# A hidden bias taken as a maximum on VectorE instead of a matmul on TensorE, in a masked-attention stage

**Profile.** One profiled execution on the slowest core, in us unless ns is written; L12 is line 12 of the kernel. 1 busy time (PEld: TensorE's weight loads), 2 busy tenths in 40 slices (PEclk: granted clock), 3 DMA queues, 4 the chain that ended last, 5 costly groups with the idle time before them and its releaser, 6 DMA issues. The chain is left out here.

```text
span 3989.3 us, 88645 instructions
## 1 busy us (share of the span) xinstructions
PE 3574.6 (90%) x30931; PEld 3065.0 (77%) x30931; DVE 2496.3 (63%) x6703; ACT 2733.0 (69%) x6945; POOL 1580.2 (40%) x1904
## 2 busy tenths in 40 slices
PE   5999999999999847489999999999999977987989
PEld 4888888888888733378888888888888857987989
DVE  4566666666666549745555555555555546688866
ACT  6878788788888648356666666666666643387767
POOL 4667667667677613023333343333333320000000
PEclk8999999999999979899999999999999988998999
DMA  2011010010110021600110000000000014432333
GB/s 73 20 36 34 28 41 28 31 39 28 33 36 23 25 70 59 205 21 30 34 32 28 28 28 28 28 28 28 28 28 28 23 46 143 143 117 80 121 106 118
DMA packets 178714, 209.35 MB, mean 52 GB/s; under 512 B 13153, under 2 KB 151137, under 8 KB 178274
## 3 DMA queue, kind: packets, MB, share of 16 engines
q1 hardware_dynamic: 178274, 203.68, 15.9%
HBM read 133.37 MB, written 70.25 MB: 51 GB/s over the span
## 5 line engine op out<-in xcount | busy, mean ns | idle before, releaser
L1111 POOL TENSOR_TENSOR a_probs<-a_exps,a_inv_sums 128x512 f32<-128x512 f32 x512 | 536.4, 1048 | 804.0 <-DVE a_inv_sums L1084 799.5
L677 POOL TENSOR_TENSOR a_probs<-a_exps,a_inv_sums 128x512 f32<-128x512 f32 x512 | 542.8, 1065 | 382.6 <-DVE a_inv_sums L640 380.8
L989 ACT ACTIVATE a_exps<-a_ps_scores,a_minus_max 128x256 f32<-128x256 f32 x1024 | 481.1, 480 | 181.7 <-DVE a_minus_max L1067 181.7
L624 DVE CUSTOM_DVE_ANT_0 a_scores_masked<-a_ps_scores,a_minus_mask 128x256 f32<-128x256 f32 x1024 | 391.2, 419 | 337.8 <-PE a_ps_scores L411 245.3
L537 ACT ACTIVATE a_exps<-a_scores_masked,a_minus_max 128x256 f32<-128x256 f32 x1024 | 516.4, 511 | 58.2 <-DVE a_minus_max L624 57.2
L975 ACT COPY a_pT<-a_ps_pT 128x512 f32<-128x512 f32 x512 | 302.3, 590 | 293.6 <-PE a_ps_pT L930 286.8
L531 ACT COPY a_pT<-a_ps_pT 128x512 f32<-128x512 f32 x512 | 300.3, 587 | 140.7 <-PE a_ps_pT L448 137.6
L930 PE MATMUL a_ps_pT<-c_ident,a_probs 128*128 128x128 f32 x2048 | 324.1, 281 | 35.2 <-ACT a_pT L975 35.0
L1067 DVE TENSOR_REDUCE a_minus_max<-a_ps_scores 128x2 f32<-128x512 f32 x512 | 343.9, 675 | 4.1 <-PE a_ps_scores L895 3.0
L448 PE MATMUL a_ps_pT<-c_ident,a_probs 128*128 128x128 f32 x2048 | 324.8, 285 | 0.0
L930 PEld LDWEIGHTS a_ps_pT<-c_ident,a_probs 128*128 128x128 f32 x2048 | 224.2, 141 | 121.1 <-issue 84.9
(11 more groups left out here) (347 smaller groups left out, 12279.7 us busy)
## 6 DMA issues: line engine op xcount, KB each, us to landing
a_ctx<-in_ctx SPq DMA_DIRECT2D x64, 256.0 KB, 3.2
x<-a_x_new SPq DMA_DIRECT2D x64, 256.0 KB, 2.1
xn<-a_xn_new SPq DMA_DIRECT2D x64, 256.0 KB, 2.1
f1u_xT_hi<-xT_dram SPq DMA_DIRECT2D x64, 256.0 KB, 2.7
f1u_xT_lo<-xT_dram SPq DMA_DIRECT2D x64, 256.0 KB, 3.0
a_x<-in_x SPq DMA_DIRECT2D x32, 256.0 KB, 3.7
a_x_res<-in_x SPq DMA_DIRECT2D x32, 256.0 KB, 3.0
f0u_xn<-xn SPq DMA_DIRECT2D x16, 512.0 KB, 3.9
```

Of the source, the lines that this page charges most:

```text
L624: nc.vector.tensor_tensor_reduce(out=scores_masked[:, s % MB, qt, :], in0=ps_scores[s % SC][:, qt, :], in1=minus_mask[:, qt, :], scale=1.0 ...
L677: nc.gpsimd.tensor_tensor(probs[:, (STEPS * b.n + s - 1) % PB], exps[:, r % EB], inv_sums[:, r % SB, :].unsqueeze(2).broadcast_to([P, TT, S]),
L989: nc.scalar.activation(exps[:, s % EB, qt, :], ps_scores[s % SC][:, qt, :], ACT.Exp, bias=minus_max[:, s % SB, qt:qt + 1], scale=1.0, accu ...
L1111: nc.gpsimd.tensor_tensor(probs[:, r % PB], exps[:, r % EB], inv_sums[:, r % SB, :].unsqueeze(2).broadcast_to([P, TT, S]), ALU.mult).then_ ...
```

**Old kernel.**

- time, median of 3 runs: 3983.48 us (3979.08 to 3983.84)
- profiled execution, its own time: 3991.03 us
- its span: 3989.3 us
- first attention stage: from the start to about 1420 us
- batches in the window 500 to 1000 us: 12
- busy in 400 to 1200 us (800 us): PE 763.8, DVE 508.4, ACT 650.8, POOL 553.9 us
- granted TensorE clock in that window: 0.98 to 0.99 of full speed

**Computes.**

```
z = softmax(x Wq (ctx Wk)^T / sqrt(16) + mask) (ctx Wv)
x = layernorm(z @ Wd, g1, be1) + q
ff = relu(x @ W1 + b1) @ W2 + b2
return layernorm(ff + x, g2, be2)
```

**Modification.** H1 moves from bank 1 to bank 2. The bias matmul of each hidden tile goes. With m = W1's product without bias, the hidden value relu(m + b1) is max(m, -b1) + b1: VectorE takes max(m, -b1) with a bias column per tile, for the high part (one operation per tile, which ScalarE did in one for both) and the low part (again one per tile), and b1 @ W2 is added to b2 once, at setup, by eight matmuls on TensorE. The bias columns come from a transpose at setup. On ScalarE and VectorE, the copies of z now stand before the outlets of a slot.

```diff
-    granules = [(0, "H1", -2, 1), (1, "H2", -2, 0), (2, "H3", -2, 1), (3, "CT", 1, 2), (3, "Y", -2, 0), (4, "Y", -2, 0),
+    granules = [(0, "H1", -2, 2), (1, "H2", -2, 0), (2, "H3", -2, 1), (3, "CT", 1, 2), (3, "Y", -2, 0), (4, "Y", -2, 0),
...
-        b1_rows, ones = t.sb("b1_rows", [P, FF], F32R), t.sb("ones", [P, S], F32R)
+        b1_minus = t.sb("b1_minus", [P, FT])
...
+                @block.tensor
+                def _(pe):
+                    pe.wait_ge(b1_loaded, 16)
+                    pe.wait_ge(ident_done, 1)
+                    nc.tensor.transpose(ps_cols[:, 0:FT], b1_rows[:], ident[0:FT, 0:FT]).then_inc(b1_turned, 1)
+                    pe.wait_ge(b1_copied, 1)
+                    pe.wait_ge(loaded["W2"], 16)
+                    for k in range(FT):
+                        last = nc.tensor.matmul(ps_b[:, 0:D], b1_cols[:, k:k + 1].broadcast_to([P, P]), stage["W2"][:, k, :],
+                                                start=k == 0, stop=k == FT - 1)
+                    last.then_inc(b1_full, 1)
...
-                    dve.wait_ge(b1_loaded, 16)
-                    dve.wait_ge(b1_zeroed, 1)
-                    nc.vector.tensor_copy(b1_rows[0:1, :], stage_b1[0:1, :]).then_inc(b1_hi_ready, 1)
-                    dve.wait_ge(b1_hi_ready, 1)
-                    nc.vector.tensor_tensor(b1_lo[0:1, :], stage_b1[0:1, :], raw(b1_rows[0:1, :]), ALU.subtract).then_inc(b1_lo_ready, 1)
...
+                    dve.wait_ge(b1_turned, 1)
+                    nc.vector.tensor_copy(b1_cols[:], ps_cols[:, 0:FT]).then_inc(b1_copied, 1)
+                    nc.vector.tensor_scalar(b1_minus[:], ps_cols[:, 0:FT], -1.0, None, ALU.mult)
+                    dve.wait_ge(rows_loaded, 16 * len(rows))
+                    dve.wait_ge(b1_full, 1)
+                    nc.vector.tensor_tensor(rows["b2"][:], ps_b[:, 0:D], rows["b2"][:], ALU.add)
...
                     for j in range(2):
                         c = slice((tile0 + j) * P, (tile0 + j + 1) * P)
-                        nc.tensor.matmul(out[:, j * S:(j + 1) * S], b1_rows[:, c], ones[:, :], start=True, stop=False)
                         last = matmul_split(nc, out[:, j * S:(j + 1) * S],
                                             [((w1[0][:, k, c], w1[1][:, k, c]), (x5T[0][:, k, :], x5T[1][:, k, :]))
-                                             for k in range(DT)], start=False)
+                                             for k in range(DT)])
...
 ScalarE
-                    if m[0] == "H":
-                        g = int(m[1])
-
-                        act.wait_ge(full["Y"], at(1, 0))
-                        nc.scalar.activation(hT[0][:, 2 * g:2 * g + 2, :], whole(m), ACT.Relu).then_inc(hi[m], 1)
...
 VectorE
+                    if m[0] == "H":
+                        first = 2 * int(m[1])
+                        dve.wait_ge(full[m], at(1, 1))
+
+                        dve.wait_ge(full["Y"], at(1, 0))
+                        for j in range(2):
+                            nc.vector.tensor_scalar(hT[0][:, first + j, :], whole(m)[:, j], b1_minus[:, first + j:first + j + 1], None,
+                                                    ALU.max).then_inc(hi[m], 1)
+                        dve.wait_ge(hi[m], at(2, 2))
+                        for j in range(2):
+                            ins = nc.vector.scalar_tensor_tensor(hT[1][:, first + j, :], whole(m)[:, j], b1_minus[:, first + j:first + j + 1],
+                                                                 raw(hT[0][:, first + j, :]), ALU.max, ALU.subtract)
+                        ins.then_inc(done[m], 1)
+                        return
                     dve.wait_ge(hi[m], at(1, 1))
-                    if m[0] == "H":
-                        tiles = slice(2 * int(m[1]), 2 * int(m[1]) + 2)
-                        nc.vector.scalar_tensor_tensor(hT[1][:, tiles, :], whole(m), 0.0, raw(hT[0][:, tiles, :]), ALU.max,
-                                                       ALU.subtract).then_inc(done[m], 1)
...
                     for s in range(STEPS):
                         maximum(b, s)
+                        exists, r = step(b, s - LAG - 3)
+                        if exists and r % HPT == HPT - 1:
+                            z, off = r // HPT, -1 if s < LAG + 3 else 0
+                            dve.wait_ge(z_hi_done, b.at(off)(ZT, z + 1))
+                            nc.vector.tensor_tensor(zT[1][:, z, :], ps_z[:, 0:S], raw(zT[0][:, z, :]),
+                                                    ALU.subtract).then_inc(z_done, 1)
                         for slot, m, off in outlets:
```

More of the change, by code:

```diff
@@ L168, in masked_attention @@
             stage = {n: ti.sb("stage_" + n, [P, FT, D] if n == "W2" else [P, DT, FF] if n == "W1" else [P, DT, D]) for n in names}
-            stage_b1, b1_lo = ti.sb("stage_b1", [P, FF]), ti.sb("b1_lo", [P, FF], F32R)
+            b1_rows, b1_cols = ti.sb("b1_rows", [FT, P]), ti.sb("b1_cols", [P, FT])
+            ps_b, ps_cols = ti.ps("ps_b", [P, 512]), ti.ps("ps_cols", [P, 512])
             gate_raw = ti.sb("gate_raw", [P, 4])
@@ L172, in masked_attention @@
             loaded = {n: ti.sem("loaded_" + n) for n in names}
-            (rows_loaded, mask_loaded, b1_loaded, b1_zeroed, b1_hi_ready, b1_lo_ready, b1_lo_placed, hi_ready, scaled) = (
-                ti.sem(x) for x in ("rows_loaded", "mask_loaded", "b1_loaded", "b1_zeroed", "b1_hi_ready", "b1_lo_ready",
-                                    "b1_lo_placed", "hi_ready", "scaled"))
+            rows_loaded, mask_loaded, b1_loaded, b1_turned, b1_copied, b1_full, hi_ready, scaled = (
+                ti.sem(x) for x in ("rows_loaded", "mask_loaded", "b1_loaded", "b1_turned", "b1_copied", "b1_full", "hi_ready", "scaled"))
             with nc.Block() as block:
@@ L183, in _ @@
                     load("Wq")
-                    sp.dma_start(stage_b1[0:1, :], w["b1"].unsqueeze(0)).then_inc(b1_loaded, 16)
+                    sp.dma_start(b1_rows[:], w["b1"].rearrange("(k p) -> k p", p=P)).then_inc(b1_loaded, 16)
                     sp.dma_start(minus_mask[:], w["mask"].rearrange("a b (t p) k -> p (a b t) k", p=P)).then_inc(mask_loaded, 16)
@@ L191, in _ @@
                         sp.dma_start(rows[n][:], w[n].partition_broadcast(P)).then_inc(rows_loaded, 16)
-                    sp.wait_ge(b1_lo_ready, 1)
-                    sp.dma_start(raw(b1_rows[1:2, :]), raw(b1_lo[0:1, :])).then_inc(b1_lo_placed, 16)
                     sp.wait_ge(rows_loaded, 16 * len(rows))
-                    sp.wait_ge(b1_lo_placed, 16)
+                @block.tensor
[9 more added lines that the diff above has]
+                    last.then_inc(b1_full, 1)
                 @block.gpsimd
@@ L202, in _ @@
                     nc.gpsimd.memset(all_absmax[:], 0.0)
-                    nc.gpsimd.memset(raw(b1_rows[:]), 0.0).then_inc(b1_zeroed, 1)
-                    nc.gpsimd.memset(raw(ones[:]), 1.0)
                     nc.gpsimd.memset(v[:], 0.0)
@@ L461, in outlet @@
                     act.wait_ge(full[m], at(1, 1))
-                    if m[0] == "H":
-                        g = int(m[1])
-                        act.wait_ge(full["Y"], at(1, 0))
-                        nc.scalar.activation(hT[0][:, 2 * g:2 * g + 2, :], whole(m), ACT.Relu).then_inc(hi[m], 1)
-                    elif m == "K":
+                    if m == "K":
                         act.wait_ge(scores_full, b.at(off - 1)(STEPS, 0))
@@ L513, in body @@
                     for s in range(STEPS):
-                        for slot, m, off in outlets:
-                            if slot == s and b.on(off) and m not in ("V", "O", "Y"):
-                                outlet(b, m, off)
                         exists, r = step(b, s - LAG - 3)
@@ L524, in body @@
                             nc.scalar.copy(zT[0][:, z, :], ps_z[:, 0:S]).then_inc(z_hi_done, 1)
+                        for slot, m, off in outlets:
+                            if slot == s and b.on(off) and m not in ("V", "O", "Y", "H0", "H1", "H2", "H3"):
+                                outlet(b, m, off)
                         exists, r = step(b, s - LAG)
@@ L566, in outlet @@
                         return
-                    dve.wait_ge(hi[m], at(1, 1))
-                    if m[0] == "H":
-                        tiles = slice(2 * int(m[1]), 2 * int(m[1]) + 2)
-                        nc.vector.scalar_tensor_tensor(hT[1][:, tiles, :], whole(m), 0.0, raw(hT[0][:, tiles, :]), ALU.max,
-                                                       ALU.subtract).then_inc(done[m], 1)
-                    elif m == "K":
+                    if m[0] == "H":
[11 more added lines that the diff above has]
+                        return
+                    dve.wait_ge(hi[m], at(1, 1))
+                    if m == "K":
                         for half in range(2):
@@ L640, in body @@
                             nc.vector.reciprocal(inv_sums[:, r % SB, :], sums[:, r % SB, :]).then_inc(inv_done, 1)
```

**Estimate beforehand.** TensorE was taken to set the pace in the first attention stage, 41.7 us per batch. Gains of 2.6 us less 1.0 given back net 1.6, or 51 us over 32 batches; with small setup and ramp losses, 3938 us (3914 to 3966).

**After the run.** Run time went up by 0.65%.

| | kernel before | kernel after |
|---|---|---|
| time, median | 3983.66 us (3979.08 to 3986.53, 4 runs) | 4008.70 us (4007.03 to 4012.44, 4 runs) |
| ratio to before | | 1.0065 (1.0048 to 1.0083) |
| span of the profiled execution | 3989.3 us | 4010.7 us |
| one batch (28 steps between x_new's starts) | 41.98 us | 43.03 us |
| TensorE's waits in these 28 batches | 53.0 us | 100.7 us |

The change made the kernel slower by 0.65%. The batch grew by 1.05 us, 28 x 1.05 = 29 us in these batches. The last x_new of the stage started at 1448.1 instead of 1420.4 us. What comes behind it, whose code is the same, took 2562.6 us instead of 2568.9 in the profiled executions; why was not followed up.

What follows compares the result with a forecast made beforehand.

Steps and rivals of the forecast that it cites:

- The gain on TensorE: First attention stage, per batch: eight bias matmuls removed save 0.95 us, and H1's bank wait of 1.2 us goes.
- The longer outlet: Hidden outlets on VectorE: one low part of 0.69 us becomes four half-size operations, growing from 0.6 to about 1.5 us.
- What is given back in slots 0 to 4: TensorE will wait for VectorE after slot 2; 12.1 us becomes about 11.0, giving back about 1.0 us per batch.
- The move of z: z pair ahead of the outlets: takes most of O's 0.5 us wait for z, say 0.4 us per batch.
- The setup: At setup, a chain of eight matmuls behind the last weight's low part adds some 4 us.
- The way to be slower that was named: Hidden outlets hold VectorE, delaying slots 0 to 4: loss 3 us per batch against 2.6 gained, 4000 us; slower given 0.04.

**Why the prediction was wrong.**

The forecast was 3938 us and the time is 4008.7 us. The main cause of the slowdown is that two places on VectorE, each between two maxima that TensorE's next scores wait for, became longer than TensorE's own work there: TensorE's waits went from 53.0 to 100.7 us in 28 batches, and its clock fell behind the longer of them. Two things made the places longer. The hidden outlets (the steps that empty the hidden tiles out of PSUM) moved from ScalarE to VectorE; with them back on ScalarE, in a kernel that leaves out the hidden bias, it took 3950.2 us instead of 4008.7. And two operations of VectorE came to run beside GpSimd's product of the probabilities and waited it out; with the product released behind them, the kernel took 3954.8 us. With both undone, again without the hidden bias, it took 3919.2 us, against 3983.7 for the kernel before. The clock's part is 20 us: with TensorE kept busy in the two waits and both left as they are, the kernel took 3988.6 us.

- **The gain on TensorE: right.** Eight bias matmuls at 0.12 us and a wait of 1.2 us for a PSUM bank were to be saved, 2.15 us per batch. From slot 0's scores to slot 2's the time fell from 6.68 us (697.35 to 704.03) to 4.77 us (708.49 to 713.26). With both things undone the batch fell from 41.98 to 39.80 us, by 2.18. That this is so near 2.15 is in part luck, as the difference also holds the lower clock of the kernel before and the waits that are left.
- **The longer outlet: right in kind, too small.** It was to grow from 0.6 to 1.5 us; it grew from 0.61 to 1.70. The half-size operations start 0.40 us apart, and 0.51 across the wait between the high parts and the low ones.
- **What is given back in slots 0 to 4: the step that failed.** The prediction walked from slot 0's scores to slot 4's, put the second maximum of slots 2 and 3 on the path, which was right, and said that 12.1 us would become 11.0. It became 12.31 (708.49 to 720.80). x_new, the first step of the output's layer norm, stands there; it took 1.62 us instead of 0.73, as it started at 717.17 and GpSimd's product at 717.21. In the kernel before, x_new had started 0.16 us ahead and the product paid, with 1.47 us instead of 1.04. With the product released behind x_new the walk took 11.56 us in the mean instead of 12.33; the rest above 11.0 is the outlet, for with that undone too it took 10.40. The Trainium skill, GPSIMD Engine Reference, Specifications, says that GpSimd shares its SBUF interfaces with VectorE, and that instructions of VectorE with two SBUF inputs contend for them; the trace agrees: both x_new and the update of the absolute maximum read two operands in SBUF, while a masked maximum with one operand in PSUM kept its 0.42 us inside a product (714.93, product from 714.76 to 715.80). The Trainium skill, SBUF — State Buffer, Terms, calls the pair of ports exclusive, the loser blocked for the whole instruction; the trace agrees here too, as the update, 0.16 us by itself, ended at 733.01 with the product's end at 732.99.
- **Shorter outlets alone do not cure it.** With them on ScalarE x_new still took 1.56 us. The timelines say what brought the two together: with 1.9 us less between the scores of slots 0 and 2, the step on y that x_new needs ends right ahead of the product (at 717.04, and in the kernel before at 705.84, 0.91 us ahead).
- **The move of z: wrong in sign.** Copying z ahead of the outlets was to save most of the 0.5 us for which the output product O waited for z, 0.4 us per batch. That wait was hidden: in the kernel before the maximum of slot 7 ended at 720.85, and slot 8's scores began at 720.91. And the move took z's low part from between the reciprocal and the update of the absolute maximum, so that the update fell into the product, 0.52 us instead of 0.19. It also put z's low part ahead of that of X5, for which H0's first matmul then waited 0.25 us. With z back in its old place the kernel took 3981.7 us, 27 less.
- **The clock: not in the sum.** The granted clock was at 1.2 instead of 2.4 GHz for 68.3 us of 28 batches, against 30.7 before; the first such stretch looked at began at 722, after a wait of 2.04 us. In the means from scores to scores it stands between slots 4 and 6, behind that wait, with 6.72 us against 5.79. With 27 needless matmuls per batch ahead of the two waiting scores, the low stretches shrank to 3.4 us, slots 4 to 6 to 5.75 us, and the kernel took 3988.6 us, 20 less, with more work. The Trainium skill, TensorE: Matmul & The Clock Gate, What's actually happening, says that the clock follows how busy TensorE has been of late; the trace agrees in kind. The sum of the waits does not tell it: with the outlets on ScalarE TensorE waited 73.2 us in 28 batches and the clock was low for 6.8, in the kernel before it waited 53.0 and the clock was low for 30.7.
- **The setup: too small.** Some 4 us were forecast for the eight matmuls behind the last weight's low part; the last operation of the setup on VectorE began at 24.94 instead of 18.50 us, 6.4 us later. The matmuls alone took 5.4 us, as 16 passes. By the first x_new this was made up (159.3 us, and 159.4 before).
- **The way to be slower that was named,** the outlets holding up slots 0 to 4 for 4000 us, came nearest to what happened. It had been given 0.04, and of its terms none was the length that x_new takes beside GpSimd's product, nor the clock.

By places, the 1.0 us per batch divide like this: slots 0 to 2 gave 2.40 us (0.48 of it because the lower clock of the kernel before had fallen there: its median is 6.69, its mean 7.17), slots 2 to 4 took 2.13 back, slots 4 to 6 0.93, slots 6 to 8 0.28, and the rest of the batch 0.09.

What stays open: what brings the clock down at one wait and not at another, since no run varied a wait alone. Whether the change pays in the kernel with its bias, with GpSimd's product released late and z's place restored, was not run, beyond the 3954.8 us above.

**What to carry to other kernels.**

An operation moved to an engine with a third of its time idle costs what the stretch between two hand-overs can bear, not what the average can: walk from one hand-over to the next and compare the sums on both engines. In such a walk, also ask of each operation of VectorE with two SBUF operands where GpSimd's instructions will stand once everything upstream has moved by a microsecond. The order of two instructions can decide which of the two engines pays, so the one that releases GpSimd's work goes behind the one that would collide with it. A wait of TensorE can cost more than its length, when the clock falls behind it: here 0.93 us per batch.

**What the runs showed of the hardware.**

- VectorE's x_new (128x512, two SBUF operands) took 0.73 to 0.75 us alone and 1.54 to 1.63 us when GpSimd's 1.04 us product started within 0.05 us of it, also where the profile has x_new 0.04 us ahead; when x_new started 0.16 us ahead, it kept 0.73 us and the product took 1.47. When it started 0.60 us into a product, it took 0.99, and the next product behind it 1.49.
- One element per partition is enough: the update of the absolute maximum took 0.52 us when it started 0.50 us before the product's end, 0.19 when 0.17 us before it, and 0.16 clear of it.
- A reduction of VectorE with one SBUF operand (128x512) took 0.66 us inside the product, as long as elsewhere (0.67).
- Work that nobody needs, put into two waits of TensorE, made the kernel 20 us faster: the clock was low for 3.4 instead of 68.3 us in 28 batches.
- Splitting a 128x512 outlet into per-tile operations cost more than its elements: VectorE starts its next work 0.61 us after one of 512 columns, 0.80 us after two of 256, and 1.70 us after the four that write both parts.
